# A token-mixing block and a ternary feed-forward block on eight cores: chain steps set further apart, later passes over w1 and w2, x3 rounded in place

**Profiler page.** The page is one execution under the profiler, slowest core; times in us unless marked ns, Lnnn a source line. Parts: engine busy times, 40 slices in busy tenths (PEclk is TensorE's granted clock), DMA queues, the critical chain, the costliest instruction groups (busy, mean ns, idle before and its releaser), DMA issues.

```text
span 2399.5 us, 34528 instructions; the slowest of 8 cores (2377.1 to 2399.5 us)
## 1 busy us (share of the span) xinstructions
PE 2130.8 (89%) x10242; PEld 1006.1 (42%) x10242; DVE 1720.0 (72%) x2524; ACT 997.1 (42%) x1360; POOL 434.6 (18%) x789
## 2 busy tenths in 40 slices
PE   3998989988889878999889855699999999999998
PEld 1343334433334333444334322355555555555553
DVE  3245356577756878777876788987887887788773
ACT  0234334444434444545433355444444444444430
POOL 1001001233311343112332123101010010100111
PEclk9999999999889999999899988899999999999999
DMA  9899999987659877798665512101112202111112
GB/s 217 230 242 275 252 246 284 318 269 264 202 163 294 281 269 235 268 284 295 231 203 206 186 66 63 52 24 50 49 36 51 66 27 58 50 35 46 36 54 70
DMA packets 183717, 392.73 MB, mean 164 GB/s; under 512 B 82504, under 2 KB 90952, under 8 KB 176876
## 3 DMA queue, kind: packets, MB, share of 16 engines
q1 hardware_dynamic: 149068, 283.53, 39.4%
q10 hardware_dynamic: 32592, 86.03, 10.0%
q0 software_dynamic: 1872, 20.97, 5.3%
HBM read 308.03 MB, written 86.02 MB: 164 GB/s over the span
## 4 chain that ended last, share of the span: by engine, by line
PE 31%; DVE 19%; issue 17%; DMA 16%; POOL 10%; ACT 5%; DVEq 1%; ACTq 0%; POOLq 0%; SPq 0%
PE ps L961 10%; PE ps L1014 10%; PE ps L976 8%; DMA xv<-x_tm 6%; DMA v_dram<-gr 5%; DVE cv L613 3%; DMA vr<-v_dram 3%; DVE hs L776 3%; PE ps L951 3%; DVE st L541 2%; ACT gr L821 2%; DVE acc L607 2%; DVE cv L598 1%; ACT sq L896 1%; ACT cv L848 1%
## 5 line engine op out<-in xcount | busy, mean ns | idle before, releaser
L961 PE MATMUL ps<-gate_t,x1T 128*128 128x512 bf16 x4608 | 1045.7, 390 | 111.0 <-ACT gr L821 90.1
L961 PEld LDWEIGHTS ps<-gate_t,x1T 128*128 128x128 bf16 x4608 | 458.1, 100 | 697.6 <-issue 189.6
L976 PE MATMUL ps<-k3w,m_t 128*128 128x386 bf16 (+1 forms) x2816 | 524.7, 332 | 91.2 <-DVE cv L613 90.6
L1014 PE MATMUL ps<-m_t,hs 128*128 128x512 fp8e4 x2048 | 489.3, 379 | 0.0
L821 ACT ACTIVATE gr<-ps 128x1024 bf16<-128x1024 f32 (+1 forms) x297 | 297.6, 1019 | 411.2 <-PE ps L961 202.5
L976 PEld LDWEIGHTS ps<-k3w,m_t 128*128 128x128 fp8e4 x2816 | 275.5, 100 | 331.2 <-issue 149.9
L848 ACT ACTIVATE cv<-ps,cw_s 128x384 f32<-128x384 f32 (+1 forms) x352 | 201.0, 571 | 426.1 <-PE ps L976 395.5
L593 DVE TENSOR_TENSOR pr<-gr,vr 128x1024 bf16<-128x1024 bf16 (+1 forms) x264 | 180.5, 684 | 219.5 <-ACT gr L821 190.4
L598 DVE SCALAR_TENSOR_TENSOR cv<-ps,cw_s,cv 128x384 f32<-128x384 f32 (+1 forms) x352 | 211.0, 599 | 161.3 <-ACT cv L848 161.2
L607 DVE TENSOR_TENSOR acc<-acc,pr 128x1024 f32<-128x1024 f32 (+1 forms) x264 | 321.3, 1217 | 0.1
L1014 PEld LDWEIGHTS ps<-m_t,hs 128*128 128x128 bf16 x2048 | 200.0, 98 | 205.5
(11 more groups left out here) (88 smaller groups left out, 1433.7 us busy)
## 6 DMA issues: line engine op xcount, KB each, us to landing
vr<-v_dram SPq DMA_DIRECT2D x288, 256.0 KB, 6.8
wf<-w_prep SPq DMA_DIRECT2D x128, 512.0 KB, 9.8
gate_t<-gw_dram SPq DMA_DIRECT2D x27, 2048.0 KB, 11.8
gate_t<-gate_prep POOLq DMA_DIRECT2D x9, 2048.0 KB, 19.9
gw_dram<-gate_t ACTq DMA_DIRECT2D x9, 2048.0 KB, 18.1
xt<-x_tm SPq DMA_DIRECT2D x32, 512.0 KB, 7.5
x_dram<-acc ACTq DMA_DIRECT2D x32, 512.0 KB, 6.2
xt<-x_dram SPq DMA_DIRECT2D x32, 512.0 KB, 4.8
```

Source lines behind the costliest of these rows:

```text
L961: mm = E.matmul(ps[0:P, u + h, :], gate_stationary(t, kc), gate_t[:, unit % 2, kc, 512 * h:512 * h + 512], start=(kc == 0), stop=(kc == DC ...
L976: mm = E.matmul(ps[:, 4 + f % 3, 0:w], m1_t[:, hc, 128 * kc:128 * kc + 128], k3w[p % 2][:, kc, 0:w], start=(kc == 0), stop=(kc == DC - 1))
L1014: mm = E.matmul(ps[:, u + h, :], hs[p % 3][:, kc, 128 * tt:128 * tt + 128], m2_t[:, kc, 512 * h:512 * h + 512], start=(kc == 0), stop=(kc ...
```

**Timings so far.**

| what | value |
|---|---|
| time, median of 3 runs | 2398.38 us (2396.61 to 2398.93) |
| the profiled execution: its own time, its span | 2401.07 us, 2399.5 us |
| slowest and fastest core's span | 2399.5 us, 2377.1 us |
| PE matmul busy | 2130.8 us (89%), 10242 matmuls |
| DVE / ACT / POOL busy | 1720.0 (72%) / 997.1 (42%) / 434.6 us (18%) |
| attention matmuls (lines 961 and 951) | 4608 + 528 |
| matmuls into the hidden layer (line 976) / out of it (line 1014) | 2816 / 2048 |
| bytes moved by DMA | 392.73 MB, mean 164 GB/s |

**Reference program.**

```python
# attention part, on x = layernorm(x): nine gates, nine shifted copies of v
v = jnp.einsum('bld,ed->ble', x, value_W)
stacked = jnp.stack([v] + [jnp.roll(v, -s, axis=1) for s in SHIFTS], axis=2)
gates = jax.nn.sigmoid(jnp.einsum('bld,ed->ble', x, gate_W)).reshape(B, L, 9, D)
out = jnp.sum(stacked * gates, axis=2)
attn = layernorm(out) * gamma + beta

# feed-forward part; bit_linear quantizes rows of x to 8 bits, w to -1, 0, 1
def act_quant(x):
    scale = 127.0 / jnp.clip(jnp.max(jnp.abs(x), axis=-1, keepdims=True), 1e-05)
    return jnp.clip(jnp.round(x * scale), -128, 127) / scale
def weight_quant(w):
    scale = 1.0 / jnp.clip(jnp.mean(jnp.abs(w)), 1e-05)
    return jnp.clip(jnp.round(w * scale), -1, 1) / scale
h = silu(depthwise_conv1d(bit_linear(x, w1), conv_w, conv_b))   # 1024 -> 4096, 3 taps
ffn = bit_linear(h, w2)                                         # 4096 -> 1024

x = x + layernorm(attn(layernorm(x)))
x = x + layernorm(ffn(layernorm(x)))
```

**Change tried.** A tile's chain now takes 24 ticks instead of 16, with chains still starting every 7 ticks. Its square goes to the scratch tile `sq` as before, but x3 and its rounding are written over `acc`, so that `sq` is held only until the maximum is taken and `acc` until the 8-bit values are made. The loads of x for the next group's layernorm are issued five ticks ahead instead of three, and their normalized tile is made and stored one and two ticks later. The pass over absolute values runs at ticks 92 to 186 with a chunk every 1.5 ticks on average (before: 24 to 150, every 2), the quantizing pass at ticks 197 to 307 with a chunk every 1.75 (before: 157 to 283, every 2); the quantized chunks have four buffers instead of two. The first loads of x are issued by ACT instead of SP. In the feed-forward part, the last steps of an output tile stand two to four ticks later.

```diff
+C_STAT_A, C_D1, C_D2, C_STAT_B, C_RES, C_STAT_C, C_OUT, C_SQ, C_MAX, C_X3, C_K3, C_KOUT = 0, 3, 4, 5, 9, 10, 12, 14, 16, 20, 22, 24
-T_ABS = 24
-T_TOT = T_ABS + 2 * NW + 3
-T_QUANT = T_TOT + 6
+ABS_AT = {92 + 3 * c // 2: c for c in range(NW)}
+T_TOT = max(ABS_AT) + 4
+QUANT_AT = {T_TOT + 7 + 7 * c // 4: c for c in range(NW)}
+T_QEND = max(QUANT_AT)
-TAIL = 8
+TAIL = 12
-    wq8, _ = alloc("wq8", [128, 2, D], F8)
-    top[0] += 2048
+    wq8, _ = alloc("wq8", [128, 4, D], F8)
...
         @block.sync
-            for k in range(4):
-                load_x(k)
             for k in range(NSTART):
-                load_x(k + 4)
                 E.wait_ge(s_x1b, k + 1)
...
-                k = LN_AT.get(tick + 3)
+                k = LN_AT.get(tick + 5)
...
-                c, odd = divmod(tick - (T_ABS - 7), 2)
-                if 0 <= c < NW and not odd:
+                c = ABS_AT.get(tick + 5)
+                if c is not None:
...
-                c, odd = divmod(tick - (T_QUANT - 5), 2)
-                if 0 <= c < NW and not odd:
+                c = QUANT_AT.get(tick + 4)
+                if c is not None:
...
         @block.gpsimd
-                q = CHAIN_AT.get(tick - 5)
+                q = CHAIN_AT.get(tick - C_STAT_B - 1)
...
-                q = CHAIN_AT.get(tick - 9)
+                q = CHAIN_AT.get(tick - C_STAT_C - 1)
...
-                q = CHAIN_AT.get(tick - 12)
+                q = CHAIN_AT.get(tick - C_MAX)
...
         @block.vector
-                            E.wait_ge(s_rnd, q - NACC + 1)
+                            E.wait_ge(s_k3, q - NACC + 1)
...
-                k = LN_AT.get(tick - 2)
+                k = LN_AT.get(tick - 3)
...
-                q = CHAIN_AT.get(tick - 12)
+                q = CHAIN_AT.get(tick - C_MAX)
...
-                q = CHAIN_AT.get(tick - 15)
+                q = CHAIN_AT.get(tick - C_K3)
...
-                    E.tensor_scalar(kb[0:P, q % 2, :], sq[0:P, :], MAGIC, cols["scm"][0:P, q:q + 1], ALU.subtract, ALU.mult).then_inc(s_k3, 1)
+                    E.tensor_scalar(kb[0:P, q % 2, :], acc[0:P, q % NACC, :], MAGIC, cols["scm"][0:P, q:q + 1], ALU.subtract, ALU.mult).then_inc(s_k3, 1)
...
         @block.scalar
+            for k in range(NSTART):
+                load_x(k)
...
-                q = CHAIN_AT.get(tick - 10)
+                q = CHAIN_AT.get(tick - C_OUT)
...
+                q = CHAIN_AT.get(tick - C_SQ)
+                if q is not None:
+                    P = tile_p(CHAIN_TILE[q])
                     E.wait_ge(s_rc, q + 1)
                     if q:
-                        E.wait_ge(s_k3, q)
+                        E.wait_ge(s_mx, q)
                     E.activation(sq[0:P, :], acc[0:P, q % NACC, :], AF.Square, bias=cols["nmu"][0:P, q:q + 1]).then_inc(s_sqr, 1)
 
-                q = CHAIN_AT.get(tick - 14)
+                q = CHAIN_AT.get(tick - C_X3)
...
-                    E.activation(sq[0:P, :], acc[0:P, q % NACC, :], AF.Identity, bias=cols["bm"][0:P, q:q + 1],
+                    if CHAIN_TILE[q] != HALO:
+                        E.wait_ge(s_x2st[q % NACC], x2st_done(q))
+                    E.activation(acc[0:P, q % NACC, :], acc[0:P, q % NACC, :], AF.Identity, bias=cols["bm"][0:P, q:q + 1],
                                  scale=cols["am"][0:P, q:q + 1]).then_inc(s_x3, 1)
                     E.wait_ge(s_x3, q + 1)
-                    E.activation(sq[0:P, :], sq[0:P, :], AF.Identity, bias=magic[0:P, 0:1]).then_inc(s_rnd, 1)
+                    E.activation(acc[0:P, q % NACC, :], acc[0:P, q % NACC, :], AF.Identity, bias=magic[0:P, 0:1]).then_inc(s_rnd, 1)
...
-                y = Y_AT.get(f - 4)
+                y = Y_AT.get(f - 6)
...
-                y = Y_AT.get(f - 6)
+                y = Y_AT.get(f - 10)
```

More of the change, by code:

```diff
@@ L224, in build_program @@
     s_vld, s_gld, s_gst, s_gsw = semaphores("vld", 6), semaphores("gld", 2), semaphores("gst", 2), semaphores("gsw", 2)
-    s_wld, s_wst, s_xt = semaphores("wld", NWF), semaphores("wst", 2), semaphores("xt", 2)
+    s_wld, s_wst, s_xt = semaphores("wld", NWF), semaphores("wst", 4), semaphores("xt", 2)
     s_x2st, s_kst, s_m1l, s_k3w = semaphores("x2st", NACC), semaphores("kst", 2), semaphores("m1l", 2), semaphores("k3w", 2)
@@ L380, in _ @@
                 for k in range(2):
-                    if tick == (T_QUANT + 2 * NW + 5, USTART[NU - 1] + 1)[k]:
-                        for s in range(2):
-                            E.wait_ge(s_wst[s], 16 * HC)
+                    if tick == (T_QEND + 9, USTART[NU - 1] + 1)[k]:
+                        for s in range(4):
+                            E.wait_ge(s_wst[s], 16 * (NW // 4))
                         if k:
@@ L400, in _ @@
                                 E.wait_ge(s_x2st[r % NACC], x2st_done(r))
-                            E.wait_ge(s_rnd, 25)
+                            E.wait_ge(s_k3, 25)
                         elif p == 1:
                             E.wait_ge(s_x2st[16], x2st_done(16))
-                            E.wait_ge(s_rnd, 17)
+                            E.wait_ge(s_k3, 17)
                         else:
@@ L407, in _ @@
                         E.dma_start_transpose(out=k3w[p % 2][:, :, 0:nr], in_=k3_d[PT0[p]:PT0[p] + nr, :]).then_inc(s_k3w[p % 2], 16)
-                y = Y_AT.get(tick - F0 + 6)
+                y = Y_AT.get(tick - F0 + 4)
                 if y is not None:
@@ L461, in _ @@
                     deviation(k)
-                q = CHAIN_AT.get(tick - 1)
+                q = CHAIN_AT.get(tick - C_STAT_A - 1)
                 if q is not None:
@@ L632, in _ @@
                     aggr(held[q, 0], mv_a[0:P, q, :], P, s_sa, q + 1)
-                q = CHAIN_AT.get(tick)
+                q = CHAIN_AT.get(tick - C_STAT_A)
                 if q is not None:
@@ L637, in _ @@
                     held[q, 0] = stats(lambda h: acc[0:P, q % NACC, 512 * h:512 * h + 512], P)
-                q = CHAIN_AT.get(tick - 2)
+                q = CHAIN_AT.get(tick - C_D1)
                 if q is not None:
@@ L645, in _ @@
                                            ALU.subtract, ALU.mult).then_inc(s_d1, 1)
-                q = CHAIN_AT.get(tick - 3)
+                q = CHAIN_AT.get(tick - C_D2)
                 if q is not None:
@@ L658, in _ @@
                     aggr(held[q, 1], mv_b[0:P, q, :], P, s_sb, q + 1)
-                q = CHAIN_AT.get(tick - 4)
+                q = CHAIN_AT.get(tick - C_STAT_B)
                 if q is not None:
@@ L663, in _ @@
                     held[q, 1] = stats(lambda h: acc[0:P, q % NACC, 512 * h:512 * h + 512], P)
-                q = CHAIN_AT.get(tick - 7)
+                q = CHAIN_AT.get(tick - C_RES)
                 if q is not None:
@@ L676, in _ @@
                     aggr(held[q, 2], mv_c[0:P, q, :], P, s_sc, q + 1)
-                q = CHAIN_AT.get(tick - 8)
+                q = CHAIN_AT.get(tick - C_STAT_C)
                 if q is not None:
@@ L702, in _ @@
                     E.tensor_reduce(wsum[:, 1:2], wpart[:, HC:NW], AX.X, ALU.add).then_inc(s_wsum, 1)
[L703 to L712, removed]
+                c = QUANT_AT.get(tick - 2)
+                if c is not None:
+                    E.wait_ge(s_wrnd, c + 1)
+                    E.tensor_scalar(wf[:, c % NWF, :], wf[:, c % NWF, :], MAGIC + 1, MAGIC - 1, ALU.min, ALU.max).then_inc(s_wcl, 1)
+                c = QUANT_AT.get(tick - 3)
+                if c is not None:
+                    E.wait_ge(s_wcl, c + 1)
+                    if c >= 4:
+                        E.wait_ge(s_wst[c % 4], 16 * (c // 4))
+                    E.tensor_scalar(wq8[:, c % 4, :], wf[:, c % NWF, :], MAGIC, None, ALU.subtract, saturate=False).then_inc(s_wq8, 1)
                 p, r = divmod(f - 7, HC)
@@ L784, in _ @@
                     y_held[y] = stats(lambda h: ps[:, 2 * (y % 2) + h, :], 128)
-                y = Y_AT.get(f - 5)
+                y = Y_AT.get(f - 8)
                 if y is not None:
@@ L798, in store_v, with load_x @@
                     E.dma_start(out=v_d[r:r + hi - lo, :], in_=gr[lo:hi, s % 3, :]).then_inc(s_vst[s % 3], 16)
+            def load_x(k):
+                if k < NSTART:
+                    s = k % 6
+                    if k >= 6:
+                        E.wait_ge(s_x1b, k - 5)
+                    for r, lo, hi in v_rows(V_ORDER[k]):
+                        E.dma_start(out=acc[lo:hi, s, :], in_=x_d[r:r + hi - lo, :]).then_inc(s_xld[s], 16)
+            for k in range(NSTART):
+                load_x(k)
             E.wait_ge(s_ini, 1)
@@ L832, in _ @@
                         E.dma_start(out=gw_d[u - 1] if u else vw_d, in_=gate_t[:, u % 2]).then_inc(s_gst[u % 2], 16)
-                k = LN_AT.get(tick - 3)
+                k = LN_AT.get(tick - 5)
                 if k is not None:
@@ L859, in _ @@
                                 E.wait_ge(s_x2st[r % NACC], x2st_done(r))
-                            E.wait_ge(s_rnd, (23, 1, 31)[p])
+                            E.wait_ge(s_k3, (23, 1, 31)[p])
```

(27 more changed lines are left out.)

**Outcome.** Faster: a run takes 4.8% less time than it did.

The changed kernel is faster: against the kernel before its ratio is 0.9515 (95% interval 0.9425 to 0.9605). Three runs took 2262.98, 2286.19 and 2296.74 us, against a median of 2398.65 us before. A fourth run (2394.17 us, a granted clock of 0.91 to 0.92 on the four cores of one die) is in the median of all four, 2291.47 us, but in no comparison here, and so with every such run of the other kernels.

What follows compares the result with a forecast made beforehand. The prediction held that TensorE should bound the attention part, but lost 215 us there, partly behind ScalarE's late evictions. Gains of 55 (waits), 35 (clock) and 8 us (feed-forward start) sum to 98 us, giving 2300 us, range 2250 to 2365.

Steps and rivals of the forecast that it cites:

- ScalarE evicts late because it stands in the chain: Attention part: ScalarE waits 148.0 us before x3 and 106.1 us before the square, so TensorE waits 90.1 us for evictions.
- four ticks instead of two before x3: Attention chain: GpSimd gets some 14 us between maximum and x3, so most of ScalarE's waiting there should go.
- 55 us of TensorE's waits: Attention part: about 55 us of the 215 us lost come back from TensorE's waits.
- 35 us of lower clock: Attention part: 35 us of the 215 us lost come back from the lower clock (0.91, 0.92) beside such waits.
- the later groups are near a transfer bound: Later attention groups: already at 269 to 293 GB/s, they receive 18 MB more, so only some 90 of 215 us count.
- The first group gains from the chunks that leave it: First group: DMA is full at 246 GB/s; about 37 chunks (18 MB, some 75 us of transfers) leave it.
- The start of the feed-forward part stays VectorE's: Start of feed-forward part: VectorE busy 51.95 of 60 us; perhaps 8 of 90.6 us of waits come back.
- the 98 forecast: Whole kernel: the summed gain, 55 us of waits, 35 us of clock and 8 us in the feed-forward start.
- The strongest way to a slower kernel: Second group: waits for shifted v and gate loads on full queues, eating all gains, about 2415 us; chance of slower 0.08.

**Why the prediction was right in its time, and where its sum was off.**

The main cause is the distance between the chain's steps. With the chain's steps alone set apart over 24 ticks (x3 over `acc`, `sq` released at the maximum) the kernel took 2294.84 and 2296.54 us instead of a median of 2399.52 us, while the place of x3 and the early release of `sq` at the old ticks gave a ratio of 1.0003 (0.9978 to 1.0027). ScalarE takes its steps in their order: in the kernel before it stood 142.7 us for GpSimd's columns before x3 and 98.9 us before the square (core 1, 380 to 1440 us), and TensorE waited 74.0 us for evictions; with the distances alone these are 30.8, 0.6 and 16.7 us. Point by point, where a stage is one of the four groups of tiles or the entry of the feed-forward part, before its first output matmul:

- *ScalarE evicts late because it stands in the chain, and four ticks instead of two before x3 take most of that away.* Right. With x3 and the steps behind it put back to two ticks after the maximum, ScalarE waited 168.5 us before x3 again, and groups 2 to 4 and the entry grew by 49 us on core 1. That kernel keeps the longer distance before the square and those of the other steps, and the chain's steps alone were worth 104 us in those stages, so the gap before x3 is, as an estimate from two different kernels, about half of it; how the rest divides among the other distances was not tried. The forecast's picture, four ticks being some 14 us for POOL's columns, leaves out that the engines do not pass a tick together: ScalarE reached x3 a median of 1.8 us after the maximum's end before and 8.7 us after the change (33 chains of core 1), while GpSimd's columns took a median of 6.7 and 7.9 us. On core 1 ScalarE still waited 33.0 us before x3.
- *About 55 us of TensorE's waits and 35 us of lower clock come back, since the later groups are near a transfer bound.* This is the step that failed, in its sizes and in its reason. On core 1 the four groups took 1310.9 us before and 1178.3 after, 132.6 us less instead of 90. TensorE's wait for evictions fell from 87.7 to 1.1 us, so the 55 us were 86.6. The other 46 us, in which the clock is not told apart from smaller waits, stand against the 35 for the clock: over the four groups the granted clock was 0.94 to 0.97 before and 0.97 to 1.00 after. The transfers did not stop it: the second group moved 321 to 329 GB/s at a full DMA share with 276 to 280 matmuls per 60 us. The 269 to 293 GB/s of the stretches read before were not the most that the queues give, and the trace of the kernel before had a window at 318 GB/s (420 to 480 us, core 3).
- *The first group gains from the chunks that leave it.* Right in the trace (319.1 instead of 356.2 us on core 1), but it was no gain by itself: with the passes over w1 and w2 alone moved the ratio was 0.9981 (0.9957 to 1.0004). On all eight cores groups 3 and 4 then grew, by 9 and 16 us in the mean, with the chain's stalls still there, and on the slowest core, core 0, the first group was only 9 us shorter while VectorE waited 53.2 us for x. Moving the loads of x alone cost 0.4% (ratio 1.0042), since the first v matmul came 5.4 us later in the mean. In the changed kernel, which has all of it, the first group took at most 329.2 us on the six cores other than 4 and 5, and groups 3 and 4 together are 6 us longer in the mean than with the chain alone, where the passes alone cost them 26 us. That the moved passes need the chain's new distances is read from these stages; passes and x loads without the chain were not run together.
- *The start of the feed-forward part stays VectorE's and gives perhaps 8 us.* Right in kind: VectorE was busy 176.5 of 199.3 us there before and 176.4 of 184.3 after, so it gave 15 us.
- *Nothing else was counted.* Missed: 13.5 us in the steady feed-forward part (835.8 to 822.3 us), which the later output steps alone bring, with a ratio of 0.9958 (0.9930 to 0.9986); and some 5 us lost at the start (first v matmul at 45.8 instead of 40.7 us).
- *The time.* That it came out near 2300 us was partly luck. Core 1 got shorter by 156 us (2397.2 to 2241.0), far more than the 98 forecast, and the run whose cores all kept a mean granted clock of 0.981 or more took 2262.98 us, 136 us less than before. The other two were held back by something that the forecast did not have: in the profiled one (2296.74 us) the slowest core, core 4, spent 140 us of the first group at a granted clock of 0.81 and took 347.1 us for the group, and in the other (2286.19 us), which has no trace, the two slowest cores show the lowest mean clocks, 0.970 and 0.971.
- *The strongest way to a slower kernel, a second group that waits for v and gates behind the denser passes.* It did not come: the group took 283.1 us on core 1 instead of 333.3.

**What to carry to other kernels.**

In a kernel whose engines walk a common list of ticks in order, read for each cross-engine step how long its producer takes (here 3.2 to 10.8 us for six dependent column steps on GpSimd) and when the consumer arrives, counted from the end of what the producer starts from, since engines pass the same tick at different times; then set the consumer later by what is missing. A wait in the queue of an engine that was only 42% busy held back the engine that bounds the kernel. A full DMA share is no measure of what the queues can move (here 246 GB/s in one window, 329 in another); look for the highest rate in the trace before a transfer bound is counted. And cut the spans into stages, core by core: moving work out of one stage can lengthen later ones by as much, and then the time of the slowest core does not fall.

**What the runs showed of the hardware that was not expected.**

In the profiled execution of the changed kernel two cores of one die ran at a granted clock of 0.81, between TensorE's two levels, for 140 us, with TensorE busy throughout, while the two others of that die kept 1.00. Windows of core 5, columns as above:

```profile
120.00:260.00 140.00, 140.00 (x532) 56.47 (x531) 67.27 (x81) 33.77 (x33) 5.00 (x11) 0.81 0.80 196
```

The same of core 6:

```profile
120.00:260.00 140.00, 139.32 (x633) 61.56 (x645) 83.30 (x101) 40.88 (x40) 7.77 (x14) 1.00 0.92 234
```

That is 532 against 633 matmuls, and the two cores, 4 and 5, have the longest spans (2295.2 and 2267.6 us). For core 4 the first group explains 28 of the 54 us by which it is longer than core 1; the rest lies mostly in the later groups, and why was not read. The Trainium skill ("TensorE: Matmul & The Clock Gate", Part 1) describes a peak-current limit that takes the whole die to 13/16 of the clock, which is 0.81. The level agrees; that the whole die shares it does not agree in this stretch, since cores 6 and 7 kept 1.00 in the same 140 us. No run here shows what set it off.

GpSimd's steps on single columns vary threefold and more: the same line took 0.86 us in one chain and 2.60 us in the next (the first step after the maximum, in the kernel with x3 two ticks after the maximum, core 1). They also got slower with the chain's new distances: GpSimd's 789 instructions were busy 434.6 us in the kernel before, 434.9 us with x3 in place at the old ticks, 537.6 us with the chain alone changed and 531.2 us in the changed kernel (slowest cores). The cause was not tested.
